# Attention stage: projections of the second sequence behind later score steps, halved products with V, earlier drain of the turned maxima, other banks

**Profile.** One profiled execution on the slowest core, in us unless ns is written; L12 is line 12 of the kernel. 1 busy time (PEld: TensorE's weight loads), 2 busy tenths in 40 slices (PEclk: granted clock), 3 DMA queues, 4 the chain that ended last, 5 costly groups with the idle time before them and its releaser, 6 DMA issues.

```text
span 1235.8 us, 18801 instructions
## 1 busy us (share of the span) xinstructions
PE 1060.2 (86%) x6628; PEld 647.5 (52%) x6632; DVE 849.0 (69%) x1864; ACT 517.4 (42%) x1125; POOL 251.1 (20%) x519
## 2 busy tenths in 40 slices
PE   3999897779999998888999998888998998776556
PEld 1444555554444666554445666554445676555345
DVE  4999625478999646479998546579997546665128
ACT  2766520336666311346665212346665213321134
POOL 3222101032221001132221101122221001223432
PEclk9999998899999999899999999889999999988769
DMA  5789300002433001004332001004346304034546
GB/s 185 266 271 285 105 0 18 1 2 95 135 125 111 1 1 29 7 2 140 121 123 82 1 1 35 1 2 152 117 125 174 85 1 120 1 81 120 181 133 235
DMA packets 74255, 113.27 MB, mean 92 GB/s; under 512 B 5944, under 2 KB 64192, under 8 KB 73266
## 3 DMA queue, kind: packets, MB, share of 16 engines
q1 hardware_dynamic: 70322, 100.08, 26.1%
q10 hardware_dynamic: 2304, 8.39, 2.0%
q0 software_dynamic: 1536, 3.60, 1.0%
HBM read 93.38 MB, written 19.27 MB: 91 GB/s over the span
## 4 chain that ended last, share of the span: by engine, by line
PE 60%; DVE 21%; issue 7%; ACT 7%; POOL 2%; another core or an unknown queue 1%; DMA 1%; DVEq 0%; POOLq 0%; SPq 0%; ACTq 0%
PE bank L901 23%; DVE hf L1680 6%; PE bank L966 4%; PE bank L1052 3%; PE bank L1068 3%; PE bank L1187 3%; PE bank L1144 2%; DVE u L1916 2%; PE bank L914 2%; PE bank L1232 2%; PE bank L1235 2%; DVE nmax L2100 2%; POOL rs L1528 2%; PE bank L1285 2%; PE bank L981 2%
## 5 line engine op out<-in xcount | busy, mean ns | idle before, releaser
L901 PE MATMUL bank<-uT,w_in 128*128 128x512 f32 (+1 forms) x584 | 284.1, 614 | 15.8 <-DVE hf L1680 11.3
L1680 DVE SCALAR_TENSOR_TENSOR hf<-bank,conv_w,hf 128x510 f32<-128x510 f32 (+2 forms) x384 | 277.7, 743 | 16.3 <-ACT hf L1389 11.1
L901 PEld LDWEIGHTS bank<-uT,w_in 128*128 128x128 f32 (+1 forms) x584 | 99.7, 187 | 112.0 <-issue 78.5
L1389 ACT ACTIVATE hf<-bank,conv_b,conv_w 128x512 f32<-128x512 f32 x128 | 99.4, 776 | 135.1 <-PE bank L901 135.1
L2100 DVE TENSOR_REDUCE nmax<-bank 128x2 f32<-128x256 f32 (+1 forms) x128 | 65.4, 553 | 58.4 <-PE bank L1235 57.6
L1052 PE MATMUL bank<-hf 64*128 64x256 f32 x512 | 91.0, 431 | 12.6 <-issue 7.2
L1528 POOL TENSOR_TENSOR rs<-ve,half 128x2 f32<-128x2 f32 x56 | 38.9, 695 | 306.8 <-DVE ve L1816 303.1
L901 PE MATMUL bank<-uT,w_gu 128*128 128x512 f32 x224 | 99.0, 593 | 0.0
L1052 PEld LDWEIGHTS bank<-hf 64*128 64x128 f32 x512 | 39.3, 187 | 70.0 <-issue 63.8
L1369 ACT ACTIVATE xc<-bank 128x512 f32<-128x512 f32 x44 | 26.3, 597 | 117.1 <-PE bank L901 77.1
L1916 DVE TENSOR_TENSOR turned_p<-dec,bank 128x768 f32<-128x768 f32 x64 | 61.0, 953 | 16.3 <-PE bank L1053 5.2
(11 more groups left out here) (306 smaller groups left out, 2096.4 us busy)
## 6 DMA issues: line engine op xcount, KB each, us to landing
hf<-cum_dram SPq DMA_DIRECT2D x32, 384.0 KB, 3.6
dec<-cum_dram SPq DMA_DIRECT2D x32, 384.0 KB, 3.5
tmp<-cum_dram SPq DMA_DIRECT2D x32, 384.0 KB, 3.6
x<-cum_dram SPq DMA_DIRECT2D x32, 384.0 KB, 3.6
y_dram<-xf SPq DMA_DIRECT2D x16, 512.0 KB
hf<-y_dram ACTq DMA_DIRECT2D x16, 512.0 KB, 4.9
w_in<-in_w_in SPq DMA_DIRECT2D x1, 3584.0 KB, 11.5
w_in<-in_w_egu SPq DMA_DIRECT2D x6, 512.0 KB, 9.6
```

Source lines behind the costliest of these rows:

```text
L901: mm = pe.matmul(plan[key][0:n, :], w[:, k, cols], uT[:, k, :], start=k == 0, stop=k == DC - 1)
L1389: act.activation(dst, plan[key][:, :], ACT.Identity, bias=conv_b[:, j:j + 1], scale=conv_w[:, j, TAPS - 1:TAPS]).then_inc(tap0.sem, 1)
L1680: ins = dve.scalar_tensor_tensor(d, x, conv_w[:, j, TAPS - 1 - s:TAPS - s], d, ALU.mult, ALU.add)
```

**Old kernel.**

| what | value |
|---|---|
| time, median of 3 runs | 1236.06 us (1235.71 to 1236.87) |
| the profiled execution's own time | 1237.55 us |
| its span, mean granted clock | 1235.8 us, 0.95 |
| PE busy | 1060.2 us (86%) |
| DVE busy | 849.0 us (69%) |
| ACT busy | 517.4 us (42%) |
| POOL busy | 251.1 us (20%) |
| chain that ended last | PE 60%, DVE 21%, issue 7%, ACT 7%, POOL 2% |

**Reference program.**

```python
def _L1_attn_ref(x, Wq, bq, Wk, bk, Wv, bv, Wo, bo):
    H = 16; D_K = 256 // H
    q = split_heads(x @ Wq + bq)
    k = split_heads(x @ Wk + bk)
    v = split_heads(x @ Wv + bv)
    scores = jnp.einsum('bhqd,bhkd->bhqk', q, k) / jnp.sqrt(jnp.float32(dk))
    causal = jnp.tril(jnp.ones((n, n), dtype=bool))
    scores = jnp.where(causal[None, None], scores, -jnp.inf)
    attn = jax.nn.softmax(scores, axis=-1)
    out = jnp.einsum('bhqk,bhkd->bhqd', attn, v)
    return out @ Wo + bo

x = x + _layernorm(_L0_attn_ref(_layernorm(x), ...))
x = x + _layernorm(_L0_ffn_ref(_layernorm(x), ...))
x = x + _layernorm(_L1_attn_ref(_layernorm(x), ...))
x = x + _layernorm(_L1_ffn_ref(_layernorm(x), ...))
```

**Change tried.** It reorders the attention; no product, maximum or exponential is added or dropped.

- Queries and keys of the second sequence: before, all four groups were computed behind steps 1 and 2; now one group each behind steps 4, 5, 6 and 7, and ScalarE copies them out between the first exponentials. The values of the second sequence move from behind step 3 to behind step 1.
- The products with V of OT(0) to OT(3) are made in two halves, one before each of the steps 9 to 16, in place of a whole one before each odd step.
- VectorE takes the turned maxima (`keep_maxima`) and the outputs ahead of the maxima of step n, not after them, and the next round's rmsnorm of `u` at steps 5 and 6, not 10 and 14.
- Banks of `dt`, V(1), S, ST, NM(3) and of the second sequence's Q and K are others.

```diff
@@ bank plan
-            plan.use("dt", 4, r)
+            plan.use("dt", 2, r)
...
             plan.use(("T", "att", 0), 6, r)
-            for j in range(2):
-                for c in range(DC):
-                    plan.use(("Q", c, j), 6 * c, r)
-                    plan.use(("K", c, j), 6 * c + 1, r)
-                if j == 0:
-                    plan.use(("T", "att", 1), 0, r)
+            for c in range(DC):
+                plan.use(("Q", c, 0), 6 * c, r)
+                plan.use(("K", c, 0), 6 * c + 1, r)
             plan.use(("V", 0), 2, r)
-            plan.use(("V", 1), 1, r)
+            plan.use(("T", "att", 1), 0, r)
+            plan.use(("V", 1), 6, r)
             for k in range(APAIRS):
-                plan.use(("S", k), (4, 2)[k % 2] if k < LAG else (2, 6)[k % 2], r)
+                plan.use(("S", k), 4 if k in (0, 2) else (6, 2)[k % 2], r)
             for k in range(APAIRS):
-                plan.use(("ST", k), 2 if k > 10 and k % 2 == 1 else 4, r)
+                plan.use(("ST", k), 2 if k > 11 and k % 2 == 0 else 4, r)
             plan.use(("NM", 0), 1, r)
+            for c in range(DC):
+                plan.use(("Q", c, 1), c, r)
+                plan.use(("K", c, 1), 1 - c, r)
             for f in range(APAIRS // 2):
                 if f % 2 == 0 and f < 6:
-                    plan.use(("NM", f // 2 + 1), 1, r)
+                    plan.use(("NM", f // 2 + 1), 1 if f < 4 else 6, r)
@@ TensorE
-                        if n == LAG:
-                            pe.wait_ge(*plan.drained(("K", 1, 1), r))
...
-                    for i in range(2):
+                    for i in parts:
...
-                add_at = [LAG + 4 + 2 * f if f <= 4 else LAG + 3 + 2 * f for f in range(APAIRS // 2)]
+                add_at = {9: (0, (0,)), 10: (0, (1,)), 11: (1, (0,)), 12: (1, (1,)), 13: (2, (0,)), 14: (2, (1,)),
+                          15: (3, (0,)), 16: (3, (1,)), 17: (4, (0, 1)), 18: (5, (0, 1)), 20: (6, (0, 1))}
+                fillers = {4: ("Q", 0, 1), 5: ("K", 0, 1), 6: ("Q", 1, 1), 7: ("K", 1, 1)}
                 for n in range(APAIRS + LAG):
-                    if n >= LAG and (n - LAG) % 4 == 0 and n - LAG < APAIRS:
-                        turn_maxima((n - LAG) // 4)
...
                     if n in add_at:
-                        add_o(add_at.index(n))
+                        add_o(*add_at[n])
                     scores(n if n < APAIRS else None, n - LAG if LAG <= n < APAIRS + LAG else None)
+                    if n >= 4 and n % 4 == 0 and n <= APAIRS:
+                        turn_maxima(n // 4 - 1)
                     if n == 0:
                         transposes(pe, "att", 3, u, 1, r)
+                    if n == 1:
                         pe.wait_ge(*plan.drained(("T", "att", 1), r))
-                    if n in (1, 2):
-                        queries_keys(n - 1, 1)
-                    if n == 3:
                         values(1)
+                    if n in fillers:
+                        queries_or_keys(*fillers[n])
@@ ScalarE
+                turned("att", 1, r)
+                keep_queries_or_keys("Q", 0, 1)
 
                 for k in range(APAIRS):
...
                     act.activation(prT[k % 6], pair_banks(("ST", k))[:, :, 0:TRI], ACT.Exp)\
                         .then_inc(plan.drains(("ST", k)), 1)
+                    if k < 3:
+                        keep_queries_or_keys("KQK"[k], (k + 1) // 2, 1)
@@ VectorE
                 for n in range(APAIRS):
-                    maxima(n)
-                    if n == 3:
-                        keep_values(1)
+                    if n >= 10 and n % 2 == 0:
+                        outputs(n // 2 - 5)
                     if n >= 4 and n % 4 == 0:
                         keep_maxima(n // 4 - 1)
-                    if n in (10, 14) and r < LAST:
-                        ahead_rmsnorm(r + 1, (n - 10) // 4)
-                    if n >= LAG + 4 and n % 2 == 1:
-                        outputs((n - LAG - 4) // 2)
+                    maxima(n)
+                    if n == 1:
+                        keep_values(1)
+                    if n in (5, 6) and r < LAST:
+                        ahead_rmsnorm(r + 1, n - 5)
+                outputs(3)
                 keep_maxima(3)
```

More of the change, by code:

```diff
@@ L1180, in _, with queries_or_keys @@
                 pe.wait_ge(w_sem["att"], 32)
[L1181 to L1189, removed]
+                def queries_or_keys(name, c, j):
+                    key, cols = (name, c, j), slice(j * HALF, (j + 1) * HALF)
+                    pe.wait_ge(*plan.before(key, r))
+                    for k in range(DC):
+                        mm = pe.matmul(plan.of(key, r)[:, cols], w_att[:, k, "QK".index(name), c * P:(c + 1) * P],
+                                       uT[:, k, cols], start=k == 0, stop=k == DC - 1)
+                    mm.then_inc(plan.fills(key), 1)
                 transposes(pe, "att", 3, u, 0, r)
@@ L1193, in _ @@
                 for c in range(DC):
-                    queries_keys(c, 0)
+                    for name in "QK":
+                        queries_or_keys(name, c, 0)
                 def values(j):
@@ L1257, in turn_maxima, with add_o @@
                     mm.then_inc(plan.fills(("NM", q)), 1)
-                def add_o(four):
+                def add_o(four, parts=(0, 1)):
                     key = ("OT", four)
-                    pe.wait_ge(causal.sem, causal.at(r, 4 * four + 4))
-                    pe.wait_ge(*plan.before(key, r))
-                    for i in range(2):
+                    if parts[0] == 0:
+                        pe.wait_ge(causal.sem, causal.at(r, 4 * four + 4))
+                        pe.wait_ge(*plan.before(key, r))
+                    for i in parts:
                         for k in (2 * four, 2 * four + 1):
@@ L1276, in add_o @@
                                                    skip_group_check=True)
-                    mm.then_inc(plan.fills(key), 1)
+                    if parts[-1] == 1:
+                        mm.then_inc(plan.fills(key), 1)
                 def project_o(j):
@@ L1289, in _ @@
                 values(0)
-                add_at = [LAG + 4 + 2 * f if f <= 4 else LAG + 3 + 2 * f for f in range(APAIRS // 2)]
+                add_at = {9: (0, (0,)), 10: (0, (1,)), 11: (1, (0,)), 12: (1, (1,)), 13: (2, (0,)), 14: (2, (1,)),
+                          15: (3, (0,)), 16: (3, (1,)), 17: (4, (0, 1)), 18: (5, (0, 1)), 20: (6, (0, 1))}
+                fillers = {4: ("Q", 0, 1), 5: ("K", 0, 1), 6: ("Q", 1, 1), 7: ("K", 1, 1)}
                 for n in range(APAIRS + LAG):
-                    if n >= LAG and (n - LAG) % 4 == 0 and n - LAG < APAIRS:
-                        turn_maxima((n - LAG) // 4)
+                    if n == 9:
+                        for j in range(2):
+                            pe.wait_ge(*plan.drained(("V", j), r))
                     if n in add_at:
-                        if n == add_at[0]:
-                            for j in range(2):
-                                pe.wait_ge(*plan.drained(("V", j), r))
-                        add_o(add_at.index(n))
+                        add_o(*add_at[n])
                     scores(n if n < APAIRS else None, n - LAG if LAG <= n < APAIRS + LAG else None)
+                    if n >= 4 and n % 4 == 0 and n <= APAIRS:
+                        turn_maxima(n // 4 - 1)
                     if n == 0:
                         transposes(pe, "att", 3, u, 1, r)
+                    if n == 1:
                         pe.wait_ge(*plan.drained(("T", "att", 1), r))
-                    if n in (1, 2):
-                        queries_keys(n - 1, 1)
-                    if n == 3:
                         values(1)
+                    if n in fillers:
+                        queries_or_keys(*fillers[n])
                     if n == 17:
@@ L1474, in _, with keep_queries_or_keys @@
                                    ACT.Copy).then_inc(plan.drains(("LT", j)), 1)
[L1475 to L1484, removed]
-                                                 bias=qbias[:, c, e:e + 1], scale=parity[:, 6 + e:7 + e])
[L1486 to L1490, removed]
-                                                 bias=kbias[:, c, e:e + 1], scale=parity[:, 4 + e:5 + e])
-                        ins.then_inc(plan.drains(key), 1)
+                def keep_queries_or_keys(name, c, j):
+                    key, cols = (name, c, j), slice(j * HALF, (j + 1) * HALF)
+                    act.wait_ge(*plan.full(key, r))
+                    for e in range(2):
+                        if name == "Q":
+                            ins = act.activation(qT[e][:, c, cols], plan.of(key, r)[:, cols], ACT.Identity,
+                                                 bias=qbias[:, c, e:e + 1], scale=parity[:, 6 + e:7 + e])
+                        else:
+                            ins = act.activation(kT[e][:, c, cols], plan.of(key, r)[:, cols], ACT.Identity,
```

(10 more changed lines are left out.)

**Outcome.** The kernel now needs 3.1% less time.

The changed kernel takes 1198.99 us (median of 8 runs, 1196.09 to 1200.38); the kernel before took 1236.58 us beside it. The ratio is 0.9689, 95% interval 0.9672 to 0.9707: 37.6 us or 3.1% faster.

The account below looks back on a forecast made before the run. The prediction saw TensorE's chain, alternating with exponentials from step 5, then VectorE around steps 11 to 15, as the bound. Terms of 7.2 us a round, taken as 5 for overlap, gave 20 us in four rounds: 1216 us, range 1205 to 1232.

Parts of the forecast that it names:

- a denser TensorE may keep its clock: TensorE in the attention, whose clock was 0.50 in steps 6 and 7; named as possible, counted as nothing.
- The discount for overlap: Sum for one attention round: terms of 7.2 us together overlap, so 5 us a round were taken, 20 us in four.
- two of them, 2.7 us together: Products with V in halves, 0.8 us a round, and the rmsnorm of `u` leaving VectorE's crowded part, up to 1.9 us.
- The two waits in the head, 2.0 us: Attention head: a score step goes under the 0.69 us wait for uT, a projection under the 1.32 us maxima wait.
- the chain runs through TensorE without a gap up to step 4: Attention, start of each round: the chain of waits was said to have no TensorE gap before step 5.
- Moved projections, 2.1 us: Three of four groups of queries and keys move into steps 5 to 7, where about 0.7 us each was idle.
- Earlier drain of the turned maxima: Later in the attention round: the maxima wait of 0.73 us was to shrink by some 0.4 us.
- rmsnorm moved off "crowded" VectorE, up to 1.9 us: Two `u` operations of 0.98 us leave VectorE's crowded steps 11 to 15; up to 1.9 us, except in the last round.
- Halved products, 0.8 us: Products with V: halves cover about 0.2 us more per pair of steps than whole ones, four times a round.
- The rival, 1244 us: Half clock in steps 5 to 8 every round: moved projections overflow the waits, about 2 us a round lost; slower, chance 0.08.

**Why the prediction missed, though the direction was right.**

The kernel became 37.6 us faster (1236.58 to 1198.99 us, ratio 0.9689); forecast were 1216 us, 20 us less, with a range of 1205 to 1232 us. The main cause of the measured outcome: work of TensorE that stood ahead of the first turned score was put under waits (a turned score is the second computation of a pair's scores, from which ScalarE takes the exponential). That made the head of each round's attention, from the first score to the first exponential, 5.0 us shorter (15.69 to 10.68 us, 20.0 us in four rounds), and it kept TensorE's clock up where it had fallen to half in three of four rounds (12.5 us). The steps behind the head, from one exponential to the next, give 3.3 us at full clock, and 2.7 us lie outside these stretches. That the clock is a cause of its own was measured: with matmuls of no use in TensorE's waits and no work moved, the old kernel got back 11.0 of the 12.5 us in these steps.

- **The step that failed: the clock was seen and counted as nothing.** The prediction named a granted clock of 0.50 in two steps of round 1 (it held over nearly all of four, 0.57 on the mean), said that a denser TensorE may keep its clock, and took no gain from it. Before, PE waited 1.32 us ahead of the first turned score and 0.73 us ahead of the next, and then its clock fell to 0.50, which is the 1.2 GHz level, where the rest ran at 1.00, 2.4 GHz. The four steps behind the first exponential took 11.9 and 11.7 us in rounds 1 and 2, and 8.8 us in round 3, where the clock stayed up. With the matmuls of no use, which made the two waits 0.75 and 0.20 us, and nothing else changed, PE was 8.21 us busy of 8.80, the clock stayed at 1.00 and the kernel took 1222.90 us, 13.4 us less than before. So the pauses cost more than their own length. The Trainium skill, page "TensorE: Matmul & The Clock Gate", section "A second HAM failure mode: psum-queue depth-cycling", says of another kernel, in bf16, that TensorE, idle briefly and often between groups of matmuls as it goes through its PSUM banks, swings between the two rates. The trace agrees in rounds 1 and 2, where waits of 0.73 us are for a bank pair that ScalarE still reads; the wait of 1.32 us is for the queries into which VectorE puts the maxima. Which rounds fall can't be read from the pauses alone: rounds 0 and 3 of the old kernel had the same waits as 1 and 2 and kept the clock in these steps.
- **The discount for overlap came near by luck.** The terms added up to 7.2 us a round, and 5 us were taken because they overlap. At full clock the measured gain is 5.8 us (round 3: 48.85 to 43.02 us), but not because terms overlapped: two of them, 2.7 us together, were worth 0.2 us, and another, the earlier drain in the steps, gave 1.4 us in place of 0.4. With 5.8 us a round and 2.7 us outside, but no clock, the time would have been about 1211 us, inside the range; the clock alone put it outside.
- **The two waits in the head, 2.0 us: held.** With them the head lost 5.0 us, 2.9 to 3.0 us of it the three moved groups and the rest the waits for uT (0.69 us) and the maxima (1.32 us). The prediction put a projection under the whole of the second wait; 0.51 us of it are due to VectorE's new order, as the old order in the new kernel showed. Its sentence that the chain runs through TensorE without a gap up to step 4 doesn't fit the wait of 0.69 us for uT that its own sum counts.
- **Moved projections, 2.1 us: held.** They took 2.9 us from the head and gave back 0.6 us in three steps (2.14, 2.24, 2.14 us in place of 1.97 or 1.98), net 2.3 us. Put back into the head they made the kernel 18.6 us slower, 1217.62 us: 3.72 us a round in the head, of which 0.9 us is the wait for the turned maxima that lost its cover, and a low clock in three rounds.
- **Earlier drain of the turned maxima: under-rated.** Beside the head, 0.4 us were forecast. With VectorE's old order in the new kernel it took 1206.23 us against 1198.99 us: 0.51 us more in the head, 0.56 and 0.88 us more in the fourth and eighth step, which follow a turn. The same reorder alone in the old kernel brought no gain, 1239.26 us against 1236.33 us: there the first turned score takes a bank that the scores of pair 4 hold until their maxima are taken, so the head grew by 0.44 us; the eighth step fell by 0.80 us, but a low clock in round 3 and more of it in round 0 took that away. The other banks, which the prediction gave no value, are what makes this part work in the head.
- **rmsnorm moved off "crowded" VectorE, up to 1.9 us: worth nothing.** Back at its old place in the new kernel, the time was 1199.09 us against 1198.99 us. In the old kernel VectorE was 4.8 us busy of 5 there, but around both rmsnorm operations the steps were paced by score, exponential (0.82 us) and next score at 1.98 us; the operation ended only 0.06 us after the scores that the next maxima need. A high busy share was read as a limit, and the row it came from lies at TensorE's steps 10 to 12, not 11 to 15 as the prediction had it. VectorE does set the pace in the eighth step, 3.16 us, by the maxima and `keep_maxima` behind a turn, and there its order counts, not the rmsnorm.
- **Halved products, 0.8 us: 0.17 us a round.** A whole product of 0.9 us fitted into a step of 1.98 us as well. Made whole again the kernel took 1204.08 us, 5.1 us more, of which the products' own steps are 0.7 us; 3.2 us are one stretch of low clock in round 0.
- **The rival, 1244 us, did not come.** It needed half clock in the steps with the moved projections; they ran at 1.00 in all four rounds.
- **Given back:** step 11 took 0.71 us and takes 1.91 us, as its turned score no longer has a second bank pair; step 12 fell from 3.44 to 2.27 us, so nearly nothing remains of either.
- **Not run alone:** the values of the second sequence at their earlier place, and the other bank of `dt`.

**What to carry to other kernels.**

When the record shows half clock in a stage that pauses for under 1.5 us at a time, price it from the rows before forecasting: compare the same steps in a round where the clock stayed up (here 8.8 against 11.9 us), and count that as a term of its own. Look for independent TensorE work that stands ahead of the pauses and put it into them in small pieces; here pieces of 0.96 us in waits of 0.73 us cost 0.17 to 0.26 us a step and saved 0.96 us each where they had stood. Look at once at which bank each wait is for: an earlier drain gives nothing to a fill that needs another bank of the same draining engine. A busy share near 100% is no limit by itself; the pitch of the steps with and without the work tells.

**What the runs showed of the hardware.**

TensorE's granted clock fell to half after waits of 1.32 and 0.73 us in two of four rounds of a stage that, in the round that kept full clock, was 6.23 us busy of 8.80; matmuls without any use, put into these waits, kept it at 1.00 and made the whole program 13.4 us faster (1222.90 us). The clock elsewhere changes with edits that lie far from it: with no edit outside the attention, the rest of the program took 3.9 us less with the idle matmuls, 2.8 us of it in a stretch whose clock was 0.90 in one window before and 1.00 after; in the changed kernel, where only the bank of `dt` differs there, it took 2.7 us less. What decides where such a stretch falls stays open. Differences of 2 to 4 us in a kernel like this need the clock record beside them before they are put down to an edit.
